# Squared attention: two of eight units masked and squared whole by VectorE, the other diagonals squared by GpSimd

## The edit

Of every eight units, units 2 and 6 ("whole") are now masked by VectorE with a mask three tiles wide, whose middle tile is ones, so that all six tiles of the unit leave PSUM in one instruction; VectorE then squares all six in SBUF. ScalarE squares no tile of these units. The diagonals of all other units, even and odd, are squared by GpSimd. GpSimd also makes the wide mask once, at the start of the stage. The waits follow the new owners; their number of buffers and the lag are as they were.

```diff
+    WHOLE = (2, 6)
+    def whole(u):
+        return u % UG in WHOLE
+    def whole_units(u):
+        return sum(whole(v) for v in range(u + 1))
+    def wait_below(eng, u):
+        eng.wait_ge(below_squared, u + 1 - whole_units(u))
...
                 if u0 >= 2:
                     pe.wait_ge(causal_done, u0 - 1)
-                    pe.wait_ge(below_squared, u0 - 1)
+                    wait_below(pe, u0 - 2)
...
-                dve.tensor_tensor(diagonal(u),
+                if whole(u):
+                    dve.wait_ge(wide_made, 2)
+                    dve.tensor_tensor(m.att[:, u % SLOTS, :, :], ps[:, 2 * (u % 3):2 * (u % 3) + 2, 0:3 * 128],
+                                      m.wide[:, None, :].broadcast_to([128, 2, 3 * 128]),
+                                      ALU.mult).then_inc(causal_done, 1)
+                else:
+                    dve.tensor_tensor(diagonal(u),
                                   ps[:, 2 * (u % 3):2 * (u % 3) + 2, :]
                                   .rearrange("p k (d n) -> p k d n", n=128)[:, :, 0:3:2, :],
                                   m.causal[:, None, None, :].broadcast_to([128, 2, 2, 128]),
                                   ALU.mult).then_inc(causal_done, 1)
-                if u % 2:
+                if u % 2 and whole(u - 1):
+                    unit = m.att[:, (u - 1) % SLOTS, :, :]
                     dve.wait_ge(causal_done, u)
-                    dve.tensor_tensor(diagonal(u - 1), diagonal(u - 1), diagonal(u - 1),
-                                      ALU.mult).then_inc(diag_squared[0], 1)
+                    dve.tensor_tensor(unit, unit, unit, ALU.mult).then_inc(whole_squared, 1)
...
-                for squared in diag_squared:
-                    act.wait_ge(squared, u0 // 2 + 1)
-                act.wait_ge(below_squared, u0 + 2)
+                if whole_units(u0 + 1):
+                    act.wait_ge(whole_squared, whole_units(u0 + 1))
+                act.wait_ge(diag_squared, u0 + 2 - whole_units(u0 + 1))
+                wait_below(act, u0 + 1)
                 act.activation(a, a, ACT.Silu, scale=1.0 / AHD).then_inc(act_done, 1)
...
             for u in range(NU):
-                act.wait_ge(causal_done, u + 1)
-                act.activation(m.att[:, u % SLOTS, :, 128:N], ps[:, 2 * (u % 3):2 * (u % 3) + 2, 128:N],
-                               ACT.Square).then_inc(below_squared, 1)
+                if not whole(u):
+                    act.wait_ge(causal_done, u + 1)
+                    act.activation(m.att[:, u % SLOTS, :, 128:N], ps[:, 2 * (u % 3):2 * (u % 3) + 2, 128:N],
+                                   ACT.Square).then_inc(below_squared, 1)
...
-            for u in range(1, NU, 2):
-                pool.wait_ge(causal_done, u + 1)
-                pool.tensor_tensor(diagonal(u), diagonal(u), diagonal(u), ALU.mult).then_inc(diag_squared[1], 1)
+            pool.tensor_copy(m.wide[:, :].rearrange("p (d n) -> p d n", n=128)[:, 0::2, :],
+                             m.causal[:, None, :].broadcast_to([128, 2, 128])).then_inc(wide_made, 1)
+            pool.memset(m.wide[:, 128:256], 1.0).then_inc(wide_made, 1)
+            for u in range(NU):
+                if not whole(u):
+                    pool.wait_ge(causal_done, u + 1)
+                    pool.tensor_tensor(diagonal(u), diagonal(u), diagonal(u), ALU.mult).then_inc(diag_squared, 1)
```

More of the change, by code:

```diff
@@ L1410, in squared_attention @@
     below_squared = sem("sa_below_squared")
-    diag_squared = [sem("sa_diag_squared_v"), sem("sa_diag_squared_p")]
+    whole_squared = sem("sa_whole_squared")
+    diag_squared = sem("sa_diag_squared")
+    wide_made = sem("sa_wide_made")
     act_done = sem("sa_act_done")
@@ L2562, in place @@
     m.sa, m.pa = m.sapa[:, 0, :], m.sapa[:, 1, :]
+    m.wide = view(r + 2 * COLS, "", [3 * 128])
     m.both = view(3 * r + 8 * 2 * 3 * 128, "", [COLS])
```

## The program it belongs to

```python
def _L3_attn_ref(x, Wq, bq, Wk, bk, Wv, bv, ...):      # B, S, D = 32, 256, 32; H = 4 heads of 8
    ...
    scores = jnp.einsum('bhnd,bhmd->bhnm', qh, kh) / jnp.sqrt(jnp.float32(hd))
    causal = jnp.tril(jnp.ones((S, S), dtype=bool))
    scores = jnp.where(causal[None, None], scores * scores, 0.0)
    self_attn = jnp.einsum('bhnm,bhmd->bhnd', jax.nn.silu(scores), vh)
    ...
```

## The kernel as it stood

| | |
|---|---|
| median of 3 executions | 563.58 us (562.62 to 567.03) |
| the profiled execution, its own time | 569.3 us |
| its span | 567.5 us |
| busy over the span: TensorE, VectorE, ScalarE, GpSimd | 88%, 72%, 55%, 29% |
| masks of the 64 units, first to last start | 260.4 to 334.1 us |
| from 300 to 320 us, busy: TensorE, VectorE, ScalarE, GpSimd | 17.26, 17.43, 17.90, 13.86 us of 20 |
| granted TensorE clock there | 1.00 |

### Its profile

How to read it: one execution, slowest core, us unless ns; L and a number is a source line. 1 busy time by engine, 2 the same in 40 slices (tenths; PEclk the granted TensorE clock), 3 DMA queues, 4 the chain that set the end, 5 groups by cost and what they waited for, 6 DMA issues and landing times. The chain is left out here.

```text
span 567.5 us, 15112 instructions
## 1 busy us (share of the span) xinstructions
PE 498.3 (88%) x6269; PEld 285.9 (50%) x6269; DVE 410.1 (72%) x754; ACT 311.1 (55%) x543; POOL 162.6 (29%) x216
## 2 busy tenths in 40 slices
PE   8957779999988898988888888979999999899993
PEld 3446644466766563346555544434653565356520
DVE  5759977685354489968788868776776776767664
ACT  3256635233343211256988877255766676567583
POOL 0106423000000000043566750000682187038500
PEclk9878999998999879999999998999999999999998
DMA  8400007000000076000000000000000000000002
GB/s 263 46 6 5 3 2 243 1 2 1 1 2 2 0 159 140 0 3 0 3 1 2 2 2 21 0 8 13 1 3 8 6 1 2 13 1 2 1 7 77
DMA packets 22559, 15.02 MB, mean 26 GB/s; under 512 B 17465, under 2 KB 20569, under 8 KB 22362
## 3 DMA queue, kind: packets, MB, share of 16 engines
q1 hardware_dynamic: 22490, 14.00, 9.8%
HBM read 8.71 MB, written 1.08 MB: 17 GB/s over the span
## 5 line engine op out<-in xcount | busy, mean ns | idle before, releaser
L2353 DVE TENSOR_REDUCE R<-ps 128x4 f32<-128x1024 f32 x48 | 56.6, 1221 | 20.1 <-PE ps L1861 19.8
L2176 ACT ACTIVATE R<-ps 128x512 f32<-128x512 f32 x96 | 52.0, 597 | 11.3 <-PE ps L1873 11.2
L2259 POOL TENSOR_TENSOR R<-R 128x512 f32<-128x512 f32 x42 | 53.5, 1273 | 14.8 <-ACT R L2176 14.8
L1615 POOL TENSOR_TENSOR R<-R 128x512 f32<-128x512 f32 x32 | 45.4, 1419 | 35.6 <-DVE R L1548 35.6
L1548 DVE TENSOR_TENSOR R<-ps,lasting 128x512 f32<-128x512 f32 x64 | 41.1, 685 | 11.7 <-PE ps L1468 11.7
L1873 PE MATMUL ps<-tmpA,R 32*128 32x256 f32 x384 | 48.4, 378 | 0.0
L1582 ACT ACTIVATE R<-R 128x1536 f32<-128x1536 f32 x32 | 47.3, 1479 | 0.1
L1861 PE MATMUL ps<-R,tmpA 32*128 32x256 f32 x384 | 46.0, 392 | 0.1
L1468 PE MATMUL ps<-R,Q 32*128 32x128 f32 (+1 forms) x512 | 29.9, 346 | 10.0 <-ACT R L1598 10.0
L1873 PEld LDWEIGHTS ps<-tmpA,R 32*128 32x128 f32 x384 | 36.6, 185 | 0.5
L1468 PEld LDWEIGHTS ps<-R,Q 32*128 32x128 f32 x512 | 23.9, 184 | 20.8 <-DVE R L1548 16.9
(11 more groups left out here) (340 smaller groups left out, 1093.9 us busy)
## 6 DMA issues: line engine op xcount, KB each, us to landing
R<-z SPq DMA_DIRECT2D x32, 128.0 KB, 2.4
R<-in_qv SPq DMA_DIRECT2D x1, 2560.0 KB
x<-in_x SPq DMA_DIRECT2D x4, 256.0 KB, 3.5
out<-x SPq DMA_DIRECT2D x4, 256.0 KB, 2.9
lasting<-in_lasting SPq DMA_DIRECT2D x1, 811.0 KB, 8.6
early<-in_early SPq DMA_DIRECT2D x1, 793.5 KB, 7.3
scatter<-in_scatter SPq DMA_DIRECT2D x1, 512.0 KB, 5.8
P<-scratch_w SPq DMA_DIRECT2D x16, 32.0 KB, 2.5
```

The source lines that it names most:

```text
L1615: pool.tensor_tensor(diagonal(u), diagonal(u), diagonal(u), ALU.mult).then_inc(diag_squared[1], 1)
L2176: act.activation(m.et[:, g % 2, j, :], ps[:, turned_bank(g, j), :], ACT.Exp)\
L2259: pool.tensor_tensor(m.esum[:, g % 2, two, :], m.et[:, g % 2, two, 0:N], m.et[:, g % 2, two, N:2 * N], ALU.add).then_inc(sg["halves_added" ...
L2353: dve.tensor_reduce(m.parts[:, g % 2, :, a:a + 2, 3 * g].rearrange("p s i -> p i s"), ps[:, a:a + 2, :].rearrange("p i (s m) -> p i s m", ...
```

## Timing with the edit

Change in run time: +1.1%.

The changed kernel took 570.64 us (median of 4 executions, 569.54 to 574.01), the kernel before 563.83 us in the same comparison: ratio 1.0109, 95% interval 1.0061 to 1.0156. So the change makes the kernel slower, by half a per cent to one per cent. The ratios leave disturbed executions out and so need not be the quotients of the medians.

A forecast was written before the change was run, and what follows sets the result against it. A loop between engines, not one full engine, bounds the stage; +0.71 us a group over eight groups gives +5.7, the tail some 0.3, a little off for slack: 569 us, range 563.5 to 574.

The forecast's parts named there:

- What sets the pace: In the stage, a loop of VectorE mask, ScalarE square, TensorE scores and next mask sets 2.20 us per pair.
- The group before: Eight units of the stage: 2.41 + 3 x 2.20 = 9.01 us before, 9.72 after, so +0.71 us.
- Times eight groups: Over the whole stage, the +0.71 us of one group counted for eight groups: +5.7 us.
- The tail: At the end of the stage, expected to gain some 0.3 us in length.
- it barely matters: GpSimd's 48 squares for 32, 68 us; two in a row delay the Silu behind them, expected to fit barely.
- The strongest way to the other side: In the stage, ScalarE at 2.24 us a pair is the limit; 16 squares less give back 6.1 us: 557.5 us.

The follow-up runs named there:

- the repeat: The changed kernel run again with nothing edited, against the kernel before: 570.49 us (10 executions) against 569.08 us (31 executions), ratio 1.0049 (1.0012 to 1.0087).

## Afterwards

### Why the prediction was right in direction and mis-sized in the sum

**The main cause.** The kernel got slower because VectorE's whole-unit square and the group's copy-out fall into the same pair of units. There VectorE runs four instructions back to back, 2.94 us from mask to mask, where the kernel before took 2.41 us. Six such pairs in the loop cost 6 x 0.53 = 3.2 us; the start of the stage gave 0.4 us back and its tail cost 0.5, which makes the 3.3 us by which the stage grew (78.39 to 81.70 us). With the copy-out moved to a pair in which VectorE idles, and nothing else changed, the stage took 78.65 us and the kernel 566.4 us.

**What sets the pace: right for some pairs only.** The prediction took a loop from mask to ScalarE's square to scores to mask, and not one full engine, as the limit, and expected ordinary pairs to keep 2.20 us, whole ones to need 2.36 and the one with copy-out 2.96 us. They took 2.19 to 2.24, 2.34 and 2.94 us, so the lengths hold. The loop itself holds in one pair of the four, the one behind a copy-out, where TensorE waits for ScalarE's square. In the next two TensorE is a full engine: it also has the matmuls of a position term to run there, and no gap. TensorE alone, in the kernel before (L1468 scores, L1496 values, L1478 position term):

```profile
300.40 0.94 PE L1468 MATMUL ps<-R,Q 32*128 32x256 f32 x16 [0.67 <-ACT R L1598]
301.26 0.86 PE L1496 MATMUL ps<-R 128*32 128x256 f32 x16
302.05 0.70 PE L1478 MATMUL ps<-relt,tmpA 128*128 128x256 f32 x2
302.68 0.94 PE L1468 MATMUL ps<-R,Q 32*128 32x256 f32 x16
303.55 0.86 PE L1496 MATMUL ps<-R 128*32 128x256 f32 x16
304.33 0.70 PE L1478 MATMUL ps<-relt,tmpA 128*128 128x256 f32 x2
304.96 0.94 PE L1468 MATMUL ps<-R,Q 32*128 32x256 f32 x16
```

From scores to scores these two pairs take 2.28 us each (300.40, 302.68, 304.96), and the same 2.28 us after the change (303.81, 306.09, 308.37).

**The group before: mis-sized.** The step "a group goes from 2.41 + 3 x 2.20 = 9.01 to 9.72 us: +0.71" has its second number right (9.71) and its first wrong. One turn of 2.20 us, the one behind a copy-out, was taken for three; the other two, which TensorE fills, took 2.29 and 2.28 us. The group before was 9.18 us, and the loss 0.53 us a group.

**Times eight groups: mis-sized.** The +5.7 us counted all groups alike. Only seven pairs hold both a whole unit and a copy-out (the eighth copy-out follows the last unit), and behind the seventh there is no mask to hold up, which leaves six. The first sixteen units cost 0.12 us together, although they hold one long pair (+0.53): in the fourteen units ahead of it the changed kernel was 0.41 us faster. In that stretch, 262 to 274 us before, ScalarE was busy 10.77 of 12 us, as it also makes the values there; that the squares taken from ScalarE paid there is argued from this row, not shown by a run. The tail grew by 0.52 us (5.36 to 5.88), where 0.3 was expected; it did so too with the copy-out moved (5.89 us) and with GpSimd squaring odd units only (5.89 us), and shrank to 5.19 us without the whole-unit square. The rows show how: the last Silu starts within 0.1 us of the end of GpSimd's last square. That square starts later by the 0.27 us that the wide mask takes longer (0.87 us to the next mask for 0.60), and beside VectorE's wide square it took 1.68 us, where it took 1.42 before and 1.04 with the wide square left out. The stage lost 3.3 us, not 5.4 to 5.7.

**The predicted 569 us and the first 570.64.** They lie close by luck, not because the sum was right. The sum started from a median of 563.6 us for the kernel before, which measured 569.08 us over 31 executions in the repeat, and added 5.4 us. The first comparison gave +6.8 us from four executions a side, the repeat with 10 and 31 executions +2.8 us (0.7 to 5.0), and the stage's own +3.3 us agrees with the repeat.

**GpSimd: right that it barely matters, wrong in size.** 48 squares were put at 68 us; they took 59.5, for the reason in the last section. The Silu does wait for them, 6.9 us in eight waits, but with GpSimd squaring odd units only 1.7 us in two waits were left, one at the start and one in the tail, and the stage still took 81.5 us. What GpSimd's length does cost is about a quarter of a microsecond in the tail.

**The strongest way to the other side: fell.** Had ScalarE been the limit, the 16 squares taken from it would have given back 6.1 us. Its idle time before the Silu grew to 8.1 us instead, and the masks came no sooner: even with the copy-out moved out of VectorE's way a group took 9.22 us, against 9.18 before. Without VectorE's square of the whole units, with the same relief of ScalarE, the kernel was 0.42% faster than before (the interval just reaches no change), 2.6 us in the stage; and 2.0 us of that (6 x 0.34) stand in the pair with copy-out, 2.07 us for 2.41, which is VectorE's own time.

### What to carry to other kernels

Moving work between engines in a pipelined loop is costed pair by pair, not as a mean over the group: by the mean durations of its instructions VectorE had less to do in eight units after the change (8.6 us) than before (8.9 us), yet a group got longer (9.18 to 9.71 us), because the wide square and the copy-out met in one pair, and VectorE, which runs its instructions in program order, didn't make this up in the 0.92 us that it then waited. List what each engine runs in each turn, look for an engine without a gap in each (here TensorE in two of four), put the rare work (a copy-out) into the turn with the longest gap, and take the turn's length from several turns of the trace, not from one.

### What the runs showed of the hardware

**A VectorE square in SBUF holds up GpSimd.** GpSimd's 128x512 square took 1417 to 1422 ns each time in the kernel before, where one of VectorE's SBUF squares always ran beside it. With VectorE's square of the whole units left out of the changed kernel, VectorE has no square of that kind at all, and all 48 took the same short time (duration min/median/max):

```profile
L1635 POOL TENSOR_TENSOR R<-R x48: 1039/1041/1043, 262.4 to 333.9; 128x512 f32<-128x512 f32 x48
```

In the changed kernel both kinds stand side by side: min 1032, max 1687 ns, and the long ones are those that start during the 768-column VectorE square. In one such pair VectorE's square runs from 301.10 to 302.05 and the GpSimd square from 301.26 to 302.94: 1.04 us back from its end is 301.90, so it stood nearly until VectorE was done. VectorE's square never gave way (946 to 949 ns), but it was always the first to start; the other order isn't shown by any run. The masks, with one operand in PSUM, cost GpSimd nothing: in the run without whole-unit squares they ran on beside GpSimd, and all 48 squares were short. This bears out what the Trainium skill says in "SBUF — State Buffer", section "Who interferes with whom": a VectorE instruction with two SBUF inputs contends with a GpSimd instruction that reads SBUF, the port pair that the two share is an exclusive lock, and a VectorE instruction with at most one SBUF input, outside its two-port modes, does not contend.

**TensorE's clock makes executions of one kernel differ by microseconds.** Behind the stage, the same 16 matmuls took 10.13 us in the profiled execution of before and 7.14 us in that of after. The windows around them, first before, then after (length, busy time of TensorE, weight loads, VectorE, ScalarE, GpSimd, granted clock, DMA share, GB/s):

```profile
350.00:357.50 7.50, 6.17 (x8) 2.56 (x9) 5.65 (x10) 5.28 (x8) 0.00 (x0) 0.54 0.00 0
```

```profile
356.80:364.00 7.20, 7.13 (x17) 3.31 (x18) 7.10 (x12) 4.00 (x6) 0.00 (x0) 1.00 0.00 0
```

The granted clock was 0.54 there, mostly its lower level of 1.2 GHz, against 1.00, though TensorE had idled 1.60 us ahead of these matmuls in both. Such drops come and go between executions of unchanged code: from 40 to 60 us the granted clock was 0.78 in one profiled execution of the changed kernel and 0.60 in another. So a change worth 3 us is read from its stage, and only then from four medians.
